# Recurrence of a gated delta rule: GpSimd makes the pair products of group m+3 at the start of round m, ahead of the output products of group m-1

### What is the reference?

```python
def step(S, inp):
    qt, kt, vt, gt, bt = inp
    S = S * jnp.exp(gt)[..., None, None]
    pred = jnp.einsum('bhk,bhkv->bhv', kt, S)
    dv = (vt - pred) * bt[..., None]
    S = S + jnp.einsum('bhk,bhv->bhkv', kt, dv)
    ot = jnp.einsum('bhk,bhkv->bhv', qt, S)
    return (S, ot)
_, o = jax.lax.scan(step, S0, xs)
```

### What does the change do?

In rounds 1 to 4 the pair products of group m+3 move from behind the keys of group m+1 to the start of the round, ahead of the outputs of group m-1, on GpSimd; TensorE's `sum_pairs(m + 3)` moves to the start of its round as well. Round 0 stays as it was, and rounds 5 to 7 have no pair products.

```diff
@@ TensorE
                 for m in range(M):
+                    if 1 <= m < M - 3:
+                        sum_pairs(m + 3)
                     if m >= 1:
                         sum_o(m - 1)
                     if m + 1 < M:
                         sum_keys(m + 1)
                     if m == 0:
                         sum_pairs(2)
-                    if m + 3 < M:
-                        sum_pairs(m + 3)
+                        sum_pairs(3)
@@ GpSimd
                 for m in range(M):
+                    if 1 <= m < M - 3:
+                        pair_products(m + 3)
                     if m >= 1:
                         outputs(m - 1)
                     if m + 1 < M:
...
                         pair_products(2)
                         later_coefficients()
                         scale_queries(0)
-                    if m + 3 < M:
-                        pair_products(m + 3)
+                        pair_products(3)
                     if m + 1 < M:
                         scale_queries(m + 1)
```

### What does the profiler show before the change?

How to read it: one execution, slowest core, us unless ns; L and a number is a source line. 1 busy time by engine, 2 the same in 40 slices (tenths; PEclk the granted TensorE clock), 3 DMA queues, 4 the chain that set the end, 5 groups by cost and what they waited for, 6 DMA issues and landing times. The chain is left out here.

```text
span 822.1 us, 12794 instructions
## 1 busy us (share of the span) xinstructions
PE 663.3 (81%) x3893; PEld 495.5 (60%) x3893; DVE 592.6 (72%) x2041; ACT 356.8 (43%) x766; POOL 428.7 (52%) x415
## 2 busy tenths in 40 slices
PE   3894744886876856887999799999878989999777
PEld 2341523564664655777566599999454546666556
DVE  5995989999899899985455433443495666767567
ACT  1784453233133133326322645555243156565485
POOL 2401555879969958963047323333422666676404
PEclk9997966978977967896799989999987999999959
DMA  4265590000010013101541500000400000000003
GB/s 120 60 149 124 96 136 0 0 2 1 0 27 1 1 27 140 28 1 27 187 124 53 154 15 24 27 24 28 115 2 10 1 1 1 2 1 2 1 1 102
DMA packets 52066, 37.28 MB, mean 45 GB/s; under 512 B 10656, under 2 KB 43584, under 8 KB 52000
## 3 DMA queue, kind: packets, MB, share of 16 engines
q1 hardware_dynamic: 49760, 31.87, 16.5%
q0 software_dynamic: 2240, 4.61, 1.7%
HBM read 16.11 MB, written 11.44 MB: 34 GB/s over the span
## 5 line engine op out<-in xcount | busy, mean ns | idle before, releaser
L970 ACT ACTIVATE B_P<-B_S,B_Gam 128x64 f32<-128x64 f32 x127 | 52.4, 413 | 163.6 <-DVE B_S L1271 163.2
L574 POOL TENSOR_TENSOR B_work<-B_S,q 128x1024 f32<-128x1024 f32 (+2 forms) x36 | 82.1, 2313 | 31.0 <-issue 29.6
L2042 POOL TENSOR_TENSOR U_p<-U_p,U_sum 128x512 f32<-128x512 f32 x64 | 65.2, 1040 | 33.7 <-DVE U_sum L2112 33.7
L1554 POOL DMA_INDIRECT expert_y<-X_xd,M_token x38 | 36.5, 959 | 85.7 <-ACT X_xd L1681 85.7
L1832 DVE TENSOR_TENSOR X_eT<-X_sg,bank 128x512 f32<-128x512 f32 x38 | 26.1, 688 | 61.6 <-PE bank L1622 56.0
L1271 DVE TENSOR_REDUCE B_S<-B_P 128x32 f32<-128x160 f32 x254 | 67.6, 306 | 0.9 <-DVE B_P L1258 0.8
L689 PE MATMUL bank<-B_work,ident 128*128 128x128 f32 x448 | 58.9, 296 | 8.0 <-POOL B_work L574 8.0
L1250 DVE TENSOR_REDUCE B_X<-xT_buf 128x16 f32<-128x144 f32 x256 | 64.3, 292 | 0.3 <-DVE xT_buf L1240 0.3
L689 PEld LDWEIGHTS bank<-B_work,ident 128*128 128x128 f32 x448 | 56.9, 210 | 10.1 <-issue 6.9
L1258 DVE TENSOR_TENSOR B_P<-B_X,bank 128x128 f32<-128x128 f32 x254 | 60.0, 276 | 2.7 <-PE bank L673 2.7
L2070 ACT ACTIVATE U_p<-bank,U_nmax 128x512 f32<-128x512 f32 x64 | 43.4, 683 | 39.8 <-DVE U_nmax L2107 39.8
(11 more groups left out here) (315 smaller groups left out, 1745.6 us busy)
## 6 DMA issues: line engine op xcount, KB each, us to landing
X_xd<-sorted_x SPq DMA_DIRECT2D x10, 258.0 KB, 5.4
sorted_x<-B_zero SPq DMA_DIRECT2D x1, 2560.0 KB, 17.0
A_x<-in_L_attn_hidden SPq DMA_DIRECT2D x8, 256.0 KB, 4.5
q<-A_proj SPq DMA_DIRECT2D x8, 256.0 KB, 3.3
x<-A_proj SPq DMA_DIRECT2D x8, 256.0 KB, 3.9
v<-A_proj SPq DMA_DIRECT2D x8, 256.0 KB, 4.5
expert_y<-B_zero SPq DMA_DIRECT2D x1, 2048.0 KB, 19.0
B_work<-v SPq DMA_DIRECT2D x32, 64.0 KB, 2.0
```

Of the source, the lines that this page charges most:

```text
L574: return eng.tensor_tensor(out, S[:, st + n0:st + n1, :, :].rearrange("p n v k -> p k n v"), bc(q4[:, :, m * NB + n0:m * NB + n1, i], 3, D ...
L970: nc.scalar.activation(P2[:, n % 2, :, :, C].rearrange("p v k -> p (v k)"), S[:, n % SR, :, :].rearrange("p v k -> p (v k)"), ACT.Copy, sc ...
L2042: nc.gpsimd.tensor_tensor(row, row, ssum[:, n:n + 1].to_broadcast([P, T]), ALU.mult).then_inc(s_nr, 1)
```

### What were the times without the change?

| | before |
|---|---|
| time, median of 3 runs | 816.01 us (815.47 to 818.29) |
| time of the profiled execution | 823.91 us |
| span of the profile | 822.1 us |
| VectorE busy | 592.6 us (72%) |
| TensorE busy, matmuls | 663.3 us (81%) |
| GpSimd busy | 428.7 us (52%) |
| ScalarE busy | 356.8 us (43%) |
| of 238 to 266 us (round 4): VectorE, GpSimd busy | 27.74, 27.56 us |
| of 204 to 238 us (round 3): VectorE, GpSimd busy | 30.44, 27.23 us |
| of 266 to 300 us (round 5): VectorE, GpSimd busy | 30.84, 24.65 us |

### Did it help?

The edit hardly moved the run time (-0.48%).

Twenty timed runs of each kernel gave 814.27 us for the changed one (median; 810.96 to 817.46) against 818.81 us (813.14 to 823.8) for the kernel before. The ratio is 0.9952, with a 95% interval of 0.9931 to 0.9974: the change takes 3.9 us off, between 2.1 and 5.6 us. The medians lie 4.5 us apart, the means (818.54 and 814.63 us) 3.9 us, and the ratio goes by the means. The kernel before had shown 816.01 us in its first three runs; over twenty its median lies 2.8 us higher. Its profiled execution, with 823.91 us, was longer than any of these twenty.

What follows compares the result with a forecast made beforehand. VectorE's serial path through the recurrence was taken as the bound; removing its waits of 3.56 and 3.16 us gave 816.0 - 6.7 = 809.3 us. With 6.2 us as likeliest gain, it predicted 809.8 us, range 807.5 to 812.5 us.

Steps and rivals of the forecast that it cites:

- The bottleneck and the path: Recurrence: VectorE sets the pace, busy nearly without a gap except waits of 3.56 and 3.16 us for TensorE's pair sums.
- The fit into GpSimd's idle time: GpSimd, front of round 2: pair products of 5.43 us fit into 4.34 us idle plus 5.43 us gained; outputs start unchanged.
- the sum of group 5 ready at about 180 us: TensorE, round 2: group 5 summed by about 180 us, some 25 us before it is wanted.
- The feared delay of outputs and keys: GpSimd's outputs and next keys delayed, VectorE waiting 5.4 us in two short rounds: 820 us; chance of over 0.3% slower 0.02.
- The size of the gain: Start of rounds 3 and 5 on VectorE: both waits vanish, 6.7 us off; 6.2 us taken as likeliest.
- a rate of 5.46 us: TensorE's pair sums took only 5.46 us in another stretch; both waits would be 1.25 us shorter, a gain of 4.2 us.
- The base: Whole kernel before the change: 816.0 us, from which the forecast gain was subtracted.

### Why was the prediction wrong?

**The bottleneck and the path: right.** The prediction read from the kernel before that VectorE walks the recurrence without a gap except for two waits for TensorE's pair sums, at the start of rounds 3 and 5, and that these lie on the path that sets the end. In the trace after, both waits are gone and the recurrence between two fixed instructions takes 173.84 instead of 180.77 us. **The main cause of the measured 3.9 us (interval 2.1 to 5.6 us) is the removal of these two waits**: a kernel that kept the old order on GpSimd and TensorE, and only let VectorE ask for the sums three chunks later, had the same recurrence (173.82 us) and nearly the same ratio (0.9969, against 0.9965 for the changed kernel timed beside it), and four profiles of the kernel before show waits of 3.2 us on average. In all eight profiles, of four kernels, this stretch took 173.8 to 174.1 us plus the waits.

**The fit into GpSimd's idle time: right.** The pair products were to fit in front of the outputs and delay nothing. They did: with them moved, GpSimd still idles 4.38 us before the outputs of group 1, and the outputs of groups 1 and 2 start at 177.44 and 204.73 us, against 176.61 and 203.93 us, an offset that comes from 0.7 us more waiting for the first keys' sum (3.4 against 2.7 us, at a granted clock of 0.50 against 0.62 from 109.2 us on), which comes ahead of all that the change moves. A detail was off without a cost: the prediction had the sum of group 5 ready at about 180 us, and it was ready at 184.1 us, since TensorE's list has other sums ahead of it that wait for ScalarE.

**The feared delay of outputs and keys: did not happen.** The strongest way to a slower kernel was that GpSimd would fall behind and keep VectorE waiting for keys. In the trace after, VectorE waits for keys only once, in the first chunk of the first round, as in the kernel before.

**The size of the gain: the step that failed.** The prediction took "3.56 + 3.16 = 6.7 us off" from one profiled execution, and then 6.2 us as likeliest. That execution had both sums at a granted clock of 0.50 (1.2 GHz), 6.7 us for 16 matmuls. In a second profile of the same kernel the granted clock was 1.00 (2.4 GHz) in both, each sum took 3.72 us, and VectorE waited 0.7 us in all; third and fourth profiles gave 2.7 us each. VectorE's wait is the sum's duration less 3.2 us (group 5) or less 3.6 us (group 7), since that much of the sum passes while VectorE is still at work. So the size of the term lay between 0.7 and 6.7 us in the four looks, 3.2 us on average, and the timed runs say 3.9 us. The prediction did hold a rate of 5.46 us against the 6.7, and put 4.2 us of gain beside it, but it took only 0.5 us off for this, where the rate of the sums takes 2.8 us off the term (6.7 to 3.9 us). A sign stood in the numbers: the profiled execution had taken 823.91 us, 7.9 us above the median of its own timed runs.

The Trainium skill, in "TensorE: Matmul & The Clock Gate", Part 1 on the clock gate, has the same two levels of the clock, and states that how many matmuls run at the lower one, counted from a kernel's start, varies from run to run of one kernel. The traces agree, and show it 200 us into the program as well: the kernel was the same, instruction for instruction, between the sums of 6.71 and of 3.72 us.

**The base: the second term that failed, and 2.8 us of the miss.** The prediction subtracted from 816.01 us, the median of three runs; twenty runs gave 818.81 us. Of the 4.5 us between the forecast of 809.8 and the measured 814.27 us, the base makes 2.8 us and the oversized gain (6.2 us forecast, 4.5 us by the medians) the other 1.7 us. With the right base and the forecast gain the sum would have been 812.6 us, still just outside the range; with the forecast base and the measured gain it would have been 811.5 to 812.1 us, inside it. With runs of the kernel before scattered over 10.7 us (813.14 to 823.8 us), a range of 807.5 to 812.5 us was too narrow for a base from three of them.

**What stays open.** What keeps the clock of one execution low in these two stretches and that of the next one high wasn't found. Ahead of the sum of group 5, which starts at about 202 us, it fell to 0.50 in all four profiles between 195.5 and 197.5 us, in or just behind an idle time of TensorE of 3.1 us; it was back at about 200 us in the second, at about 206 us in the third and fourth, and only between 207.5 and 208 us in the first. Every engine had the same work in the same order in each. The first profile was one of the longest executions, and on which chip it ran isn't on record; the second ran on another chip than the third and fourth. How the waits are distributed over the timed runs is known from four looks only, of which two came out nearly alike. A kernel with the pair products still later was 9.2 us slower (5.6 to 12.9 us), where its one profile, with 9.2 us of waits against the average of 3.2, accounts for 6.0 us; where the rest comes from is open.

### What carries over to other kernels?

A wait for TensorE can follow the granted clock of the moment, so one profile gives one sample of it: work it out at both rates (here 0.7 and 6.7 us) and take a value between them as the gain, with both as the range. When the profiled execution is longer than the timed runs, the waits it shows may be the long ones, as they were here. Take the base from enough runs to know its scatter: three runs put it 2.8 us too low. And when work is moved into another engine's idle time, compare one stretch between two fixed instructions across several profiles; in the changed kernel it repeated to 0.03 us while the spans of the same two profiles differed by 4.5 us, and in the kernel before its whole scatter of 6.1 us was the waits.

### What did the runs show of the hardware?

The same 16 matmuls of 128x256 fp32 took 3.72 us at a granted clock of 1.00, 6.71 us at 0.50, and 5.65 and 5.72 us where it rose from 0.50 to 0.9 or more while they ran, all in executions of one program. The rest of the span outside the recurrence also scattered, from 637.9 to 642.5 us over all eight profiles. In the first profiles of the two kernels that lies in the projection and router stage right behind the recurrence. TensorE was busy throughout in both: from 378 to 390 us in the kernel before, at a granted clock of 0.50, it got 58 matmuls done, and from 372 to 384 us in the changed one, at 0.64, it got 75. The step that follows this stage on VectorE came 10.4 us earlier (398.8 to 388.4 us) when the recurrence had given only 6.1 us by its end. This, too, belongs to the execution and not to the change: from the end of the recurrence to that step the kernel before took 44.3 us in one profile and 39.9 us in another, and the changed one 40.0 and 44.3 us. Read alone, the first pair of profiles would have credited the change with 10.3 us (822.1 to 811.8 us).
